# The end of a fused graph and mixture-of-experts kernel: which tiles begin beside the last steps, and how the last slot is routed

**Profiler page.** The page is one execution under the profiler, slowest core; times in us unless marked ns, Lnnn a source line. Parts: engine busy times, 40 slices in busy tenths (PEclk is TensorE's granted clock), DMA queues, the critical chain, the costliest instruction groups (busy, mean ns, idle before and its releaser), DMA issues.

```text
span 1769.8 us, 22976 instructions
## 1 busy us (share of the span) xinstructions
PE 1208.9 (68%) x5570; PEld 918.2 (52%) x5570; DVE 765.4 (43%) x2642; ACT 499.7 (28%) x1088; POOL 1075.9 (61%) x1032
## 2 busy tenths in 40 slices
PE   3223778774775588677768857866667686877896
PEld 2101343452553366556556645755556574655786
DVE  8401654452445344444523544444444435445421
ACT  4200000210220034214312521422424233334564
POOL 3474036656666566676666666676566666663577
PEclk9855989776887689788978978988878897888998
DMA  9732045433333344344434434444334344332444
GB/s 339 250 104 68 1 132 181 140 97 106 108 97 109 90 120 108 102 114 108 108 102 105 116 98 117 101 117 111 102 105 111 102 101 110 99 104 61 103 70 49
DMA packets 125081, 197.46 MB, mean 112 GB/s; under 512 B 23955, under 2 KB 94024, under 8 KB 124712
## 3 DMA queue, kind: packets, MB, share of 16 engines
q0 software_dynamic: 63088, 130.30, 29.6%
q1 hardware_dynamic: 59417, 64.89, 11.5%
q10 hardware_dynamic: 2446, 0.80, 0.2%
HBM read 153.82 MB, written 49.27 MB: 115 GB/s over the span
## 4 chain that ended last, share of the span: by engine, by line
PE 43%; another core or an unknown queue 18%; issue 15%; DVE 12%; ACT 6%; DMA 2%; DVEq 2%; POOL 1%; SPq 1%; ACTq 0%; POOLq 0%
PE psum L736 16%; PE psum L805 8%; PE psum L830 7%; PE psum L749 5%; DVE acc L1082 4%; PE psum L750 1%; POOL out_dram L657 1%; PE psum L784 1%; PE psum L817 1%; ACT expert_buf L597 1%; ACT region L534 1%; ACT expert_buf L589 1%; PE psum L778 1%; PE psum L761 1%
## 5 line engine op out<-in xcount | busy, mean ns | idle before, releaser
L629 POOL DMA_INDIRECT work<-h_rows,srcs x719 | 687.2, 956 | 481.4 <-PE psum L736 228.3
L1082 DVE TENSOR_TENSOR acc<-acc,psum 128x257 f32 x830 | 349.5, 421 | 800.2 <-PE psum L736 341.6
L736 PE MATMUL psum<-work 128*128 128x257 f32 x1438 | 476.5, 454 | 150.6 <-DVE acc L1082 86.8
L736 PEld LDWEIGHTS psum<-work 128*128 128x128 f32 x1438 | 285.8, 222 | 255.1 <-issue 226.2
L805 PEld LDWEIGHTS psum<-expert_buf 128*128 128x128 f32 x1680 | 230.0, 215 | 15.7 <-issue 5.7
L805 PE MATMUL psum<-expert_buf 128*128 128x128 f32 x1680 | 233.6, 298 | 4.9 <-ACT expert_buf L589 2.7
L597 ACT ACTIVATE expert_buf<-psum,b_col 128x128 f32<-128x128 f32 x420 | 119.7, 369 | 317.5 <-remote 180.1
L830 PE MATMUL psum<-region,expert_buf 128*128 x840 | 202.7, 385 | 3.2 <-ACT expert_buf L591 3.0
L830 PEld LDWEIGHTS psum<-region,expert_buf 128*128 128x128 f32 x840 | 155.3, 195 | 22.4 <-issue 5.0
L736 PE MATMUL psum<-region,work 128*128 (+1 forms) x222 | 83.4, 502 | 104.3 <-issue 68.1
L638 POOL DMA_INDIRECT queue<-pay,place_i x98 | 96.4, 984 | 89.4 <-DVE place_i L1015 57.0
(11 more groups left out here) (245 smaller groups left out, 958.9 us busy)
## 6 DMA issues: line engine op xcount, KB each, us to landing
expert_buf<-queue SPq DMA_DIRECT2D x105, 130.0 KB
work<-h_rows,srcs POOLq DMA_INDIRECT x719
region<-in_L_ffn_W_dram SPq DMA_DIRECT2D x16, 512.0 KB
h_rows<-region SPq DMA_DIRECT2D x7, 896.0 KB
own<-h_rows SPq DMA_DIRECT2D x49, 128.0 KB
own<-x_rows SPq DMA_DIRECT2D x49, 128.0 KB
out_dram<-acc SPq DMA_DIRECT2D x49, 128.0 KB, 2.2
region<-in_x_dram SPq DMA_DIRECT2D x6, 896.0 KB, 11.4
```

The costliest lines, as they stand in the source:

```text
L629: pool.indirect_dma_start(place_of(g)[:, 0:D], None, h_rows, bass.IndirectOffsetOnAxis(srcs[:, cell_of:cell_of + 1], 0)).then_inc(got[g % ...
L736: summed.up(pe.matmul(STEP_BANKS[t % BANKS][:, 0:GW], hot[:, k, :], rows, start=True, stop=True))
L1082: added.up(dve.tensor_tensor(sums, sums, STEP_BANKS[t % BANKS][:, 0:GW], ALU.add))
```

**Starting point.**

| what | before |
|---|---|
| median of 3 runs | 1782.36 us (1777.48 to 1789.91) |
| the profiled execution's own time | 1771.12 us |
| its span in the trace | 1769.8 us |
| PE (TensorE matmul) busy | 1208.9 us, 68% |
| POOL (GpSimd) busy | 1075.9 us, 61% |
| DVE (VectorE) busy | 765.4 us, 43% |
| ACT (ScalarE) busy | 499.7 us, 28% |
| chain that ended last, PE's share | 43% |

**Computes.**

```python
x = x + gnn(layernorm(x), stack([src, dst]), W, b)
x = x + ffn(layernorm(x)[None], gamma, beta, Wr, br, W1, b1, W2, b2)[0]

def gnn(h, edge_index, W, b):
    src, dst = edge_index
    msg_sum = segment_sum(h[src], dst, n)
    deg = segment_sum(ones, dst, n)
    agg = msg_sum / maximum(deg, 1.0)[:, None]
    return concatenate([h, agg], axis=1) @ W.T + b

def ffn(x, ...):
    xn = layernorm(x) * gamma + beta
    logits = xn @ Wr + br
    w = softmax(top_2(logits))
    for e in range(8):
        h = gelu(xn @ W1[e] + b1[e])
        y = y + (h @ W2[e] + b2[e]) * w_full[..., e, None]
    return y
```

**Patch.** The last slot's hops stand one or two steps behind each other, where they stood two or three apart. The batches have other sizes, 14 of them where there were 13. No expert tile begins in steps 815 to 829: one that would is put to step 830. The places and the list follow the choice sooner, and from step 277 on the scatters stand 10 steps behind the places, where it was 15. By the new schedule 27 tiles begin at step 830 or later, and 29 tiles are stored in halves, where it was 25 and 30.

```diff
+    CLEAR = 15
...
-    SIZES = [6, 6, 6, 5, 5, 5, 4, 3, 3, 2, 2, 1, 1]
+    SIZES = [6, 6, 5, 5, 4, 4, 4, 3, 3, 3, 2, 2, 1, 1]
...
+    def behind(t, n, late):
+
+        return [r for r in ends(t - n) if r < NT - 1] + [r for r in ends(t - late) if r == NT - 1]
+
...
-    def closes(t):
-
-        return [g for g, (_, _, hi) in enumerate(GROUPS) if upto(hi) - 1 == t]
+    def closes(t, n, late):
+
+        return [g for g, (_, _, hi) in enumerate(GROUPS) if upto(hi) - 1 == t - (n if hi < NT else late)]
...
-        return [r for _, lo, hi in GROUPS for r in range(lo, hi) if upto(hi) - 1 + 13 + 2 * (r - lo) == t]
+        return [r for _, lo, hi in GROUPS for r in range(lo, hi) if upto(hi) - 1 + (13 + 2 * (r - lo) if hi < NT else 5) == t]
...
-    CHOICE = [after(b, 16) for b in range(NB)]
+    CHOICE = [after(b, 15) for b in range(NB - 1)] + [after(NB - 1, 6)]
     RANKS = [t + 2 for t in CHOICE]
-    PLACES = [t + 4 for t in CHOICE]
-    LISTS = [t + 7 for t in CHOICE]
-    SCATTER = [t + AHEAD if t + AHEAD < STEPS else max(t + 3, STEPS) for t in PLACES]
+    PLACES = [t + 3 for t in CHOICE[:-1]] + [CHOICE[-1] + 2]
+    LISTS = [t + 1 for t in PLACES]
+
+    SCATTER = [t + (AHEAD if 3 * t < STEPS else AHEAD - 5) for t in PLACES]
+    SCATTER = [t if t < STEPS else max(p + 1, STEPS) for t, p in zip(SCATTER, PLACES)]
...
-            begin_at.append(t)
+            begin_at.append(STEPS if STEPS - CLEAR <= t < STEPS else t)
...
-        y_at.append(max(t + (9 if t < STEPS else 6), y_at[-1] + 1 if y_at else 0))
+        y_at.append(max(t + (9 if t < STEPS else 7), y_at[-1] + 1 if y_at else 0))
...
-            for r in ends(t - 9):
+            for r in behind(t, 9, 3):
...
-            for r in ends(t - 1):
+            for r in behind(t, 1, 1):
...
-            for r in ends(t - 4):
+            for r in behind(t, 4, 1):
...
-            for g in closes(t - 10):
+            for g in closes(t, 10, 2):
...
-            for g in closes(t - 12):
+            for g in closes(t, 12, 2):
...
-            for r in ends(t - 3):
+            for r in behind(t, 3, 1):
...
-            for r in ends(t - 6):
+            for r in behind(t, 6, 2):
...
-            for r in ends(t - 8):
+            for r in behind(t, 8, 2):
...
-            for g in closes(t - 9):
+            for g in closes(t, 9, 2):
...
-            for g in closes(t - 11):
+            for g in closes(t, 11, 2):
```

**Effect.** The kernel now needs 4.6% more time.

The kernel after takes 1861.8 us (median of 10 runs, 1848.91 to 1873.78), the kernel before 1778.39 us (median of 10, 1767.9 to 1789.91). The ratio is 1.0463, 95% interval 1.0423 to 1.0503: the change costs about 83 us. The profiled execution's span went from 1769.8 to 1869.5 us.

A forecast was written before the change was run, and what follows sets the result against it. The prediction took TensorE's stream to set the pace where the change acts, and the GpSimd queue behind the last step. Its terms, -14 - 10 + 4 + 4 = -16 us, gave 1766 us, range 1745 to 1784 us.

The forecast's parts named there:

- term for the last steps: Steps 815 to 829: with no expert tiles beginning there, 20 us in place of 34.8 us, 14 us gained.
- one for the end: Behind the last step: earlier last scatter, then 27 tiles to store, 127 us against 136.8 us, 10 us gained.
- one for an added tile: Ahead of step 815: one tile more begins there, about 4 us lost.
- one for an added batch: On VectorE: a fourteenth batch with its choice, places and list, about 4 us lost.
- the way to the other side: Along the loop: earlier scatters make GpSimd stand at places, gathers come late, about 1803 us; slower by over 1%: chance 0.09.

**Why the prediction was wrong.**

**The main cause.** The kernel after takes 4.6% longer mainly because its scatters stand too close behind the places that they wait for. Those of batches 2 to 12 stand 10 steps behind them; in the kernel before, those of batches 2 to 10 stand 15 behind, and batch 11's 11. GpSimd runs up to 17 steps ahead of the sums, as far as its ring of gather buffers lets it, and its queue is in order. A scatter 15 steps behind the places makes it stand for the last 2 of those steps, one 10 steps behind for 7. In the trace of before a step of the loop takes 1.9 us ((1597.8 - 234.1) / 714 between steps 100 and 814), which gives some 4 and 13 us a batch; the traces show 1.4 to 6.2 us and 7.8 to 15.1 us. With the distance alone put back to 15 steps, the kernel of the change went from 1.046 to 1.006 of the time before. With the distance alone changed to 10 steps in the kernel before, the ratio was 1.035, and with 5 steps 1.069. So about 4% of the 4.6% is the distance.

**The step that failed.** The prediction's sum had a term for the last steps, one for the end, one for an added tile and one for an added batch, and nothing for the nearer scatters. It named these only as the way to the other side, priced at 2 us for each of 13 batches, 1803 us in all. The direction of that case was right and its price was not. With the distance alone changed, five steps cost 68 us, 7.6 us for each of the nine batches moved. GpSimd's waits for places rose by 102 us between the traces before and after, and the span by 99.7 us. That the two nearly agree is partly chance: with only the distance changed the waits rose by 95 and 158 us and the time by 68 and 124 us, so 0.7 to 0.8 us was lost for each microsecond of waiting. The numbers for the wait stood in the kernel and its trace: 17 buffers, a distance of 15 and then 10, and 1.9 us a step.

**The last 15 steps: right in size, the reason not borne out.** Forecast 20 us in place of 34.8, since no expert tile begins in them any more; measured 20.9 us. But with the end alone changed, tiles taken out and the other batches left as they were, these steps took 30.3 us in its trace, a gain of 4.5 us. With the whole change and the distance put back to 15 they took 20.8 us. So most of the gain came only together with the new batch sizes and the packed routing, for which this forecast had no term; no run separates them further.

**Behind the last step: wrong.** Forecast 127 us in place of 136.8; measured 145.1. Two terms were too small. The last scatter was put 22 us behind the last sum at its end; it ended 31.3 us behind. Ahead of it GpSimd had waited 17.5 us for the last-but-one batch's places, and then 7.5 us for padding rows that have to be written at each queue's end, a wait that the prediction did not have. And the 27 tiles behind it took (1869.5 - 1755.8) / 27 = 4.21 us each, not 3.9: 27 x 0.31 = 8.4 us. The groups by line of the kernel after, 1660 to 1870 us, have the stores:

```profile
L664 POOL DMA_INDIRECT out_dram<-expert_buf,tok_idx x58 | 90.4, 1559 | 29.3 <-issue 17.9 <-DMA out_dram<-expert_buf,tok_idx 9.0 <-ACT expert_buf L608 2.4
```

(90.4 + 29.3) / 58 x 2 is 4.13 us a tile with all of its waits. The forecast had 3.8 us without the waits for earlier stores and 4.1 us with them, both from the kernel before, and took a middle; here these waits are 9.0 us and belong in the sum, since the store queue is what ends last. The timeline of GpSimd in the kernel after shows the waits ahead of it:

```profile
1735.98 0.97 POOL L645 DMA_INDIRECT queue<-pay,place_i  x1 [17.47 <-DVE place_i L1022]
...
1744.42 1.56 POOL L664 DMA_INDIRECT out_dram<-expert_buf,tok_idx  x1 [0.31 <-issue]
1753.49 0.99 POOL L645 DMA_INDIRECT queue<-pay,place_i  x1 [7.51 <-DMA queue<-padrow]
1754.78 0.98 POOL L645 DMA_INDIRECT queue<-pay,place_i  x1 [0.30 <-issue]
1756.07 1.61 POOL L664 DMA_INDIRECT out_dram<-expert_buf,tok_idx  x1 [0.30 <-issue]
```

With the end alone changed the kernel took 1817.4 us beside 1802.3 us, so the part that the change is named after gives nothing by itself. In the traces its last 15 steps gained 4.5 us and its end took 21.3 us more: GpSimd stood 21.0 us for the padding rows, and 28 tiles began behind the last step in place of 25. In the kernel before, GpSimd stored six tiles between the last sum and the last batch's scatter at 1675.34 us, useful work done while the places were being made. In the kernel after it stored two there, and 27 came behind.

**One more tile and one more batch: not isolated.** Forecast 4 us each. In the traces the whole change with the distance put back reaches step 814 at 1642.4 us, the change of the end alone at 1635.0 us: 7.4 us apart. By their schedules both have 77 tiles that begin ahead of step 815, so this is the fourteenth batch with the packed routing alone, and not the added tile, which only the kernel after has (78). It is one trace of each, and their times don't differ clearly.

**Still open.** It isn't shown how GpSimd's stand becomes a loss for TensorE and VectorE. When its wait at the third batch ended in the kernel after (711.4 us), the gathers up to step 377 had been issued and VectorE had reached step 367, yet VectorE's long gap there ended with step 373, inside that lead. The record of such a gap is below. It is not the density of the scatters: with the scatters 10 steps behind and set two steps apart the kernel took 1866.7 us, with one in each step 1871.7 us.

**What to carry to other kernels.**

In a kernel whose engines' streams are written out by step, compare the distance between an entry and the result that it waits for with how far the waiting engine runs ahead. Lead minus distance, times the time of a step, estimates what it will stand at each such entry; here (17 - 10) x 1.9 = 13 us, and 7.8 to 15.1 us were measured at eleven batches. At the end, ask which queue empties last, and what useful entries a reordering moves behind a wait: here the earlier scatter waited for padding rows instead, and the stores pushed behind it were all still to be paid.

**What the runs showed of the hardware.**

A stretch of the kernel after, as windows of busy time (start and end, length, then busy time and instructions of PE, PEld, DVE, ACT and POOL, granted clock, DMA share, GB/s):

```profile
872.00:886.00 14.00, 12.51 (x70) 9.82 (x69) 10.03 (x39) 2.85 (x7) 10.63 (x12) 1.00 0.42 120
886.00:904.00 18.00, 0.20 (x1) 0.00 (x0) 0.00 (x0) 1.14 (x4) 14.04 (x14) 0.65 0.38 105
904.00:920.00 16.00, 8.42 (x22) 5.34 (x22) 3.19 (x9) 1.02 (x2) 10.63 (x11) 0.61 0.37 83
```

For 18 us the records have VectorE idle, TensorE with 0.20 us and ScalarE with 1.14 us of work, while GpSimd went on at its full rhythm and the DMA engines were 38% busy. The granted clock, full before it, was 0.65 on average in the gap and 0.61 behind it. TensorE's timeline of the same stretch, then VectorE's, then ScalarE's:

```profile
875.96 0.60 PE L743 MATMUL psum<-work 128*128 128x257 f32 x2
...
881.22 1.95 PE L812 MATMUL psum<-expert_buf 128*128 128x128 f32 x16
...
884.74 1.47 PE L743 MATMUL psum<-work 128*128 128x257 f32 x6
904.61 1.20 PE L743 MATMUL psum<-work 128*128 128x257 f32 x2 [18.41 <-issue]
```

```profile
883.27 0.41 DVE L1089 TENSOR_TENSOR acc<-acc,psum 128x257 f32 x1
904.04 0.42 DVE L1089 TENSOR_TENSOR acc<-acc,psum 128x257 f32 x1 [20.36 <-remote]
```

```profile
893.50 1.14 ACT L604 ACTIVATE expert_buf<-psum,b_col 128x128 f32<-128x128 f32 x4 [13.10 <-issue]
```

Two matmuls of a step took 0.60 us ahead of the gap and 1.20 us behind it, so part of such a stand is paid again in matmuls at the lower of the two clock levels; over the whole span the mean granted clock was 0.833 before and 0.815 after.

By the records TensorE had done the matmuls of three steps by 886.2 us, yet VectorE, whose next sum needs only the first of them, began it at 904.04 us, released by an event that no instruction's record explains. ScalarE's row says the same of another result: it reads what the 16 matmuls of L812 made, which are on record as done by 883.2 us, and it began at 893.50 us. So several of TensorE's results came 10 to 18 us later than its records say; why is not shown. The trace of before has gaps of this kind too: between steps 200 and 814, nine steps of over 8 us, 112 us together, against 13 steps and 192 us after. That is 80 of the 98 us by which this stretch grew. The Trainium skill, page "Perfetto Trace Analysis", section "Per-instruction lifecycle: what the profiler-reported window actually captures", says that a matmul's end is an estimate and that the passing on of its semaphore lies outside the recorded window. The rows agree in kind, with a gap of 18 us between record and release; no run here shows what fills so long a one.
